# Softmax attention with a router: router steps in the body of the pair's variance, shorter lags between the engines' bodies

**Profile.** How to read it: one execution, slowest core, us unless ns; L and a number is a source line. 1 busy time by engine, 2 the same in 40 slices (tenths; PEclk the granted TensorE clock), 3 DMA queues, 4 the chain that set the end, 5 groups by cost and what they waited for, 6 DMA issues and landing times.

```text
span 630.8 us, 18592 instructions
## 1 busy us (share of the span) xinstructions
PE 584.1 (93%) x5668; PEld 508.3 (81%) x5668; DVE 437.8 (69%) x2138; ACT 417.7 (66%) x1051; POOL 379.9 (60%) x604
## 2 busy tenths in 40 slices
PE   8999999987899979999978999999779998999993
PEld 5889999964688669999966788878568886989993
DVE  2676778975689969999941534443438887898994
ACT  3586887978889547788623454554269983777881
POOL 5556588996067765888851333432303677477886
PEclk8999999999999979999998999999789999999997
DMA  5872000112244583333150000000012445433320
GB/s 138 247 260 65 2 10 27 35 39 97 57 121 137 144 256 91 103 92 94 52 145 1 18 19 19 18 26 18 27 31 79 137 135 140 115 97 91 94 85 24
DMA packets 59485, 53.36 MB, mean 85 GB/s; under 512 B 9371, under 2 KB 53828, under 8 KB 59068
## 3 DMA queue, kind: packets, MB, share of 16 engines
q1 hardware_dynamic: 52442, 35.67, 21.1%
q0 software_dynamic: 5568, 12.96, 6.0%
q10 hardware_dynamic: 1378, 3.55, 1.5%
HBM read 30.81 MB, written 19.83 MB: 80 GB/s over the span
## 4 chain that ended last, share of the span: by engine, by line
PE 59%; DVE 11%; POOL 10%; issue 8%; DMA 4%; ACT 3%; SPq 2%; ACTq 1%; DVEq 1%; POOLq 0%
POOL x_dram L1581 5%; PE wide L1828 5%; PE wide L1801 5%; PE bank L1814 5%; PE wide L667 4%; PE bank L1633 4%; PE wide L158 2%; DMA early<-late 2%; PE wide L711 2%; PE bank L720 2%; PE wide L1644 2%; PE bank L1262 2%; SPq L1244 2%; PE wide L684 2%; POOL rstd L1574 2%
## 5 line engine op out<-in xcount | busy, mean ns | idle before, releaser
L1633 PE MATMUL bank<-zt,late 128*128 128x128 f32 x624 | 85.0, 278 | 2.7 <-DVE room_f L1702 2.6
L1534 POOL DMA_INDIRECT sorted_dram<-rows_e,pos x64 | 64.2, 1003 | 31.8 <-issue 30.6
L1633 PEld LDWEIGHTS bank<-zt,late 128*128 128x128 f32 x624 | 77.0, 193 | 4.3 <-DVE room_f L1702 4.1
L1574 POOL TENSOR_TENSOR rstd<-var_e,half_neg 128x1 f32<-128x1 f32 x78 | 54.5, 699 | 18.0 <-DVE var_e L1711 15.8
L1644 PE MATMUL wide<-late,room_f 128*128 128x128 f32 x416 | 55.1, 275 | 0.0
L1659 ACT ACTIVATE late<-we 128x512 f32 x80 | 50.5, 631 | 6.6 <-issue 2.5
L1527 POOL TENSOR_TENSOR rstd<-var_m,half_neg 128x2 f32<-128x2 f32 x32 | 23.2, 726 | 50.1 <-DVE var_m L1437 49.2
L1776 POOL TENSOR_TENSOR var_m<-mvs,eps 128x4 f32<-128x4 f32 (+1 forms) x20 | 4.0, 199 | 81.6 <-DVE mvs L1902 81.6
L1644 PEld LDWEIGHTS wide<-late,room_f 128*128 128x128 f32 x416 | 50.6, 192 | 0.4 <-issue 0.4
L1581 POOL DMA_INDIRECT out<-xout,dest x39 | 40.3, 1034 | 11.3 <-issue 11.3
L1581 POOL DMA_INDIRECT x_dram<-xout,dest x39 | 40.1, 1029 | 9.0 <-issue 9.0
(11 more groups left out here) (315 smaller groups left out, 1796.9 us busy)
## 6 DMA issues: line engine op xcount, KB each, us to landing
rows_e<-sorted_dram SPq DMA_DIRECT2D x78, 128.5 KB, 2.1
we<-L_ffn_W SPq DMA_DIRECT2D x16, 256.0 KB
early<-late SPq DMA_DIRECT2D x128, 32.0 KB
rows_e<-y_dram SPq DMA_DIRECT2D x32, 128.0 KB
sorted_dram<-L_attn_a_x ACTq DMA_DIRECT2D x2, 1028.0 KB
y_dram<-grams SPq DMA_DIRECT2D x16, 128.0 KB, 1.8
y_dram<-att_t SPq DMA_DIRECT2D x16, 128.0 KB, 1.8
xa<-x_dram SPq DMA_DIRECT2D x3, 640.0 KB, 6.4
```

What stands on the lines that cost most here:

```text
L1534: nc.gpsimd.indirect_dma_start(sorted_dram[n][:, :], bass.IndirectOffsetOnAxis(ap=pos[:, p % 3, t:t + 1], axis=0), pay[:, p % PAYS, t, :], ...
L1574: nc.gpsimd.tensor_tensor(rstd[:, s % 3, 0:1], var_e[:, s % 3, :], half_neg[:, 0:1], ALU.pow).then_inc(g["rstd"], 1)
L1633: last = nc.tensor.matmul(to[:, (m % 2) * P:(m % 2 + 1) * P], we_t[:, c1, m * P:(m + 1) * P], zt[:, c1, 0, 0:P], start=True, stop=True)
```

**Old kernel.**

| what | before |
|---|---|
| time, median of 3 runs | 633.12 us (631.34 to 634.01) |
| the profiled execution | 632.57 us, span 630.8 us |
| granted TensorE clock, mean | 0.969 |
| PE / PEld busy | 584.1 us (93%) / 508.3 us (81%) |
| DVE busy | 437.8 us (69%) |
| ACT busy | 417.7 us (66%) |
| POOL busy | 379.9 us (60%) |
| chain that ended last, by engine | PE 59%, DVE 11%, POOL 10%, issue 8%, DMA 4%, ACT 3% |

**Task.**

```python
def _mha(x, Wqkv, bqkv, Wo, bo):        # H = 4 heads of 32; x is S=16, B=256, D=128
    S, B, _ = x.shape
    qkv = x @ Wqkv.T + bqkv
    q, k, v = jnp.split(qkv, 3, axis=-1)
    ...
    scores = jnp.einsum('bhqd,bhkd->bhqk', q, k) * (1.0 / np.sqrt(hd))
    att = jax.nn.softmax(scores, axis=-1)
    o = jnp.einsum('bhqk,bhkd->bhqd', att, v)
    ...
    return o @ Wo.T + bo

def _moe(x, Wg, W1, b1, W2, b2):        # E = 8 experts, each token goes to one
    logits = xf @ Wg.T
    idx = jnp.argmax(logits, axis=-1)
    ...
y = _layer_norm(x + _mha(x, Wqkv, bqkv, Wo, bo), g1, be1)
z = _layer_norm(y + _moe(y, Wg, W1, b1, W2, b2), g2, be2)

x = x + attn_a(_layernorm(x))
x = x + ffn(_layernorm(x))              # attention_block(0), experts(0)
x = x + attn_b(_layernorm(x))
x = x + ffn(_layernorm(x))              # attention_block(1), experts(1)
```

**Change tried.** In both attention blocks the lags of TensorE's ranking product, output projection and AV product, of ScalarE's two copies behind them and of its normalisation, and of POOL's indirect DMA are lowered by one or two bodies; TensorE's pipeline is two bodies shorter, the others one. VectorE's body holds the same operations in another order: logits, maxima and counts of a pair stand in the body of its variance, sum and reciprocal stand one body later, in that of the product. The removed lines of VectorE's body are those of the listing above and are left out here.

```diff
@@ -1266,11 +1266,11 @@
             last = nc.tensor.matmul(VR[:, t * P:(t + 1) * P], turned_rows(n, 2 * p + t),
                                     wf_qkv[:, 2 * D:], start=True, stop=True)
         last.then_inc(g["vv"], 1)
-    if has(8):
-        p, c = i - 8, (i - 8) % 3
-        if i == PAIRS + 7:
-            spin(pe, AV, 3)
-        elif i >= PAIRS + 5:
+    if has(6):
+        p, c = i - 6, (i - 6) % 3
+        if i == PAIRS + 5:
+            spin(pe, AV, 2)
+        elif i == PAIRS + 4:
             spin(pe, AV, 3 if n else 1)
         elif i > PAIRS and n:
             spin(pe, KB, 2)
@@ -1282,8 +1282,8 @@
                          start=True, stop=False)
         nc.tensor.matmul(RB[:, 0:2 * E], ones[:, :], gone[:, c, :, :].rearrange("p t e -> p (t e)"),
                          start=False, stop=True).then_inc(g["rank"], 1)
-    if has(5):
-        p = i - 5
+    if has(4):
+        p = i - 4
         pe.wait_ge(g["att_t"], o + p + 1)
         after(pe, g["wo_kept"], o + p)
         for t in range(2):
@@ -1308,8 +1308,8 @@
                     last = nc.tensor.matmul(groups[32 * j:32 * j + 32, t, h, :, :], q_x[:, c, at // 16, :, :].rearrange("p s q -> p (s q)"),
                                             k_x[:, c, :, at:at + 16], start=True, stop=True)
         last.then_inc(g["s"], 1)
-    if has(4):
-        p, c = i - 4, (i - 4) % 3
+    if has(3):
+        p, c = i - 3, (i - 3) % 3
         pe.wait_ge(p_in[c], uses(p, 3, 64))
         pe.wait_ge(g["v"], o + p + 1)
         after(pe, g["att_t"], o + p)
@@ -1327,7 +1327,7 @@
     pe.wait_ge(hat_kept, N_A + HATS_FIRST)
     pe.wait_ge(a_s["r2"], PAIRS)
 pe.wait_ge(z_kept, (n + 1) * PAIRS)
-pipeline(pe, PAIRS, 9, 1, body, PAIRS)
+pipeline(pe, PAIRS, 7, 1, body, PAIRS)
 pe.wait_ge(g["centred"], o + PAIRS)
 nc.tensor.matmul(bank[6][:, 0:E], ones[:, :], gone[:, LAST, 1, :], start=True, stop=False)
 nc.tensor.matmul(bank[6][:, 0:E], ones[:, :], hot[:, LAST, 1, :], start=False, stop=True).then_inc(totals, 1)
@@ -1337,8 +1337,8 @@
 g = m_s
 
 def body(i, s, has, lap):
-    if has(6):
-        p = i - 6
+    if has(5):
+        p = i - 5
         act.wait_ge(g["att"], o + p + 1)
         after(act, g["wo"], o + p - 2)
         nc.scalar.activation(att_t[:, p % 3, :], AV[:, 0:256], ACT.Copy).then_inc(g["att_t"], 1)
@@ -1374,8 +1374,8 @@
             rows_h = slice(2 * DM * h, 2 * DM * (h + 1))
             last = nc.scalar.activation(k_x[rows_h, c, h, :], KB[rows_h, 0:256], ACT.Copy, scale=DM ** -0.5)
         last.then_inc(g["k"], 1)
-    if has(7):
-        p = i - 7
+    if has(6):
+        p = i - 6
         c, c3 = p % PAYS, p % 3
         act.wait_ge(g["shift"], o + p + 1)
         if p >= PAYS:
@@ -1385,8 +1385,7 @@
                                         bias=shift[:, c3, t:t + 1], scale=rstd[:, c3, t:t + 1])
         last.then_inc(g["z1"], 1)
     hat_copies(act, *hats_between(n, i - 1))
-pipeline(act, PAIRS, 8, 1, body, PAIRS)
-hat_copies(act, *hats_between(n, PAIRS + 6))
+pipeline(act, PAIRS, 7, 1, body, PAIRS)
 
@on("vector")
def _(dve):
@@ -1394,114 +1393,104 @@
     weight = rank_w[:, :].unsqueeze(1).to_broadcast([P, 2, E])
...
+    q, cq = i - 8, (i - 8) % 3
+    r, cr = i - 11, (i - 11) % 3
     if has(11):
+        dve.wait_ge(g["norm"], 2 * (o + r) + 1)
+        after(dve, g["shift"], o + r - 2)
+        for k in range(2):
+            last = nc.vector.bn_aggr(mvs[:, cr, k, :], stats[:, cr, k, :])
+        last.then_inc(g["norm"], 1)
+    if has(12):
+        p = i - 12
+        early_list(dve, n, 2 * (p - K_SEEN))
+        dve.wait_ge(g["rank"], o + p + 1)
+        if p == K_SEEN:
+            full_counts(dve, n, RB[:, 2 * E:3 * E])
+        nc.vector.tensor_tensor(place[:, :, :], RB[:, 0:2 * E].rearrange("p (t e) -> p t e", t=2),
+                                hot[:, p % 3, :, :], ALU.mult).then_inc(g["placed"], 1)
+    if has(11):
+        dve.wait_ge(g["norm"], 2 * (o + r) + 2)
+        nc.vector.tensor_scalar_add(var_m[:, cr, 0:2], mvs[:, cr, 0:2, 1], EPS).then_inc(g["means"], 1)
+    if has(8):
+        dve.wait_ge(g["exp"], o + q + 1)
+        nc.vector.tensor_reduce(out=sums[:, cq, :], in_=s16[:, cq, :, :], axis=AX.X, op=ALU.add).then_inc(g["sum"], 1)
+    if has(12):
+        p = i - 12
+        dve.wait_ge(g["placed"], o + p + 1)
+        if p >= 3:
+            dve.wait_ge(sorted_[(p - 3) % PAYS], uses(p - 3, PAYS, 32))
+        nc.vector.tensor_reduce(out=pos[:, p % 3, :], in_=place[:, :, :], axis=AX.X,
+                                op=ALU.max).then_inc(g["pos"], 1)
+    if has(11):
+        after(dve, g["hot"], o + r)
+        nc.vector.tensor_tensor(gone[:, cr, 0, :], gone[:, (r - 1) % 3, 1, :], hot[:, (r - 1) % 3, 1, :], ALU.add)
+    if has(8):
+        dve.wait_ge(g["sum"], 2 * (o + q) + 1)
+        nc.vector.reciprocal(inv[:, cq, :], sums[:, cq, :]).then_inc(g["sum"], 1)
+    if has(11):
+        nc.vector.tensor_copy(pay[:, r % PAYS, :, 2 * D:].rearrange("p t a -> p (t a)").bitcast(U32),
+                              token[:, r * 2:(r + 1) * 2])
+    if has(12):
+        early_list(dve, n, 2 * (i - 12 - K_SEEN) + 1)
+    if has(8):
+        if q == 0:
+            dve.wait_ge(k_cleared, 2)
+        dve.wait_ge(g["sum"], 2 * (o + q) + 2)
+        after(dve, g["p_c"], o + q - 2)
+        nc.vector.tensor_tensor(own_half(cq), s16[:, cq, :, :].rearrange("p (a h) k -> p a h k", h=2),
+                                inv[:, cq, :].rearrange("p (a h) -> p a h", h=2).unsqueeze(3)
+                                .to_broadcast([P, HM, 2, 16]), ALU.mult).then_inc(g["prob"], 1)
+    if has(11):
+        dve.wait_ge(g["rstd"], o + r + 1)
+        after(dve, g["seen"], 2 * (o + r) - 1)
+        nc.vector.tensor_tensor(logit[:, :, :], rows_w[:, cr, :, D:], rstd[:, cr, 0:2].unsqueeze(2)
+                                .to_broadcast([P, 2, E]), ALU.mult).then_inc(g["logit"], 1)
+        nc.vector.scalar_tensor_tensor(out=shift[:, cr, 0:2], in0=mvs[:, cr, 0:2, 0], scalar=-1.0, in1=rstd[:, cr, 0:2],
+                                       op0=ALU.mult, op1=ALU.mult).then_inc(g["shift"], 1)
+        dve.wait_ge(g["logit"], 2 * (o + r) + 1)
+        nc.vector.tensor_tensor(logit[:, :, :], logit[:, :, :], wg[:, E:].unsqueeze(1).to_broadcast([P, 2, E]),
+                                ALU.add).then_inc(g["logit"], 1)
+    if has(8):
+        dve.wait_ge(g["prob"], o + q + 1)
+        after(dve, p_in[cq], uses(q, 3, 64) - 64)
+        nc.vector.transpose(p_c[:, cq, :], p_x[:, cq, :, :, :].rearrange("p g a k -> p (g a k)")).then_inc(g["p_c"], 1)
+    if has(11):
+        dve.wait_ge(g["logit"], 2 * (o + r) + 2)
+        nc.vector.tensor_reduce(out=best[:, :], in_=logit[:, :, :], axis=AX.X, op=ALU.max).then_inc(g["best"], 1)
+    if has(10):
+        p = i - 10
         dve.wait_ge(g["wo_kept"], o + p + 1)
+        nc.vector.bn_stats(stats[:, p % 3, 0, :], tmp[:, p % 3, 0, :])
+    if has(11):
+        dve.wait_ge(g["best"], 2 * (o + r) + 1)
+        nc.vector.tensor_tensor(seen[:, :, :], logit[:, :, :], best[:, :].unsqueeze(2).to_broadcast([P, 2, E]),
+                                ALU.is_ge).then_inc(g["seen"], 1)
     if has(7):
         p, c = i - 7, (i - 7) % 3
         dve.wait_ge(g["s"], o + p + 1)
         nc.vector.tensor_reduce(out=mx[:, c, :], in_=scores(p), axis=AX.X, op=ALU.max).then_inc(g["max"], 1)
+    if has(11):
+        dve.wait_ge(g["seen"], 2 * (o + r) + 1)
+        nc.vector.tensor_tensor(seen[:, :, :], seen[:, :, :], weight, ALU.mult).then_inc(g["seen"], 1)
+    if has(10):
+        p = i - 10
+        nc.vector.bn_stats(stats[:, p % 3, 1, :], tmp[:, p % 3, 1, :]).then_inc(g["norm"], 1)
+    if has(11):
+        dve.wait_ge(g["seen"], 2 * (o + r) + 2)
+        nc.vector.tensor_reduce(out=best[:, :], in_=seen[:, :, :], axis=AX.X, op=ALU.max).then_inc(g["best"], 1)
     if has(7):
         p, c = i - 7, (i - 7) % 3
         dve.wait_ge(g["max"], o + p + 1)
         nc.vector.tensor_tensor(s16[:, c, :, :], scores(p), mx[:, c, :].unsqueeze(2).to_broadcast([P, 2 * HM, 16]),
                                 ALU.subtract).then_inc(g["centred"], 1)
     if has(11):
+        dve.wait_ge(g["best"], 2 * (o + r) + 2)
+        nc.vector.tensor_tensor(hot[:, cr, :, :], weight, best[:, :].unsqueeze(2).to_broadcast([P, 2, E]),
+                                ALU.is_equal).then_inc(g["gone0"], 1)
+        dve.wait_ge(g["gone0"], o + r + 1)
+        nc.vector.tensor_tensor(gone[:, cr, 1, :], gone[:, cr, 0, :], hot[:, cr, 0, :],
+                                ALU.add).then_inc(g["hot"], 1)
     if n == 0 and i == PAIRS + 7:
         dve.wait_ge(w_o_in, 16 * (len(loads_o) + 1))
     hat_copies(dve, *hats_between(n, i - 6), of_vector=True)
@@ -1512,7 +1501,7 @@
 nc.vector.memset(hot[:, 2, 1, :], 0.0).then_inc(fold_step, 1)
 nc.vector.tensor_copy(gone[:, 2, 1, :], rooms_row[:, :]).then_inc(fold_step, 1)
 dve.wait_ge(fold_step, 7 + 3 * n)
-pipeline(dve, PAIRS, 14, 1, body, PAIRS)
+pipeline(dve, PAIRS, 13, 1, body, PAIRS)
 
```

(32 more changed lines are left out.)

**Predicted.** ScalarE's order was taken as the bound, a 9.1 us round forced into two bodies. Per block 8 to 11 us more between AV products, 4 to 5 less behind: net 5, 10 for two, 643 us, range 631 to 655.

**After the run.** Change in run time: +3.5%.

| what | before | after |
|---|---|---|
| time, median | 632.23 us (4 runs) | 654.85 us (4 runs) |
| ratio after / before | | 1.0352, 95% interval 1.027 to 1.0434 |
| the profiled execution | 632.57 us, span 630.8 us | 656.48 us, span 654.7 us |
| granted TensorE clock, mean | 0.969 | 0.949 |

A forecast was written before the change was run, and what follows sets the result against it.

The forecast's parts named there:

- ScalarE copies AV of pair p ahead of the exponential of pair p+2, so the round must fit into two bodies.: Attention blocks, ScalarE's in-order list: the round from exponential to copy of AV gets two bodies, where it had three.
- VectorE's work is only reordered: Attention blocks, VectorE's body: same work in another order; the path was said to change through ScalarE's order. No size given.
- The round is 9.1 us, read at the ramp; the body grows to 4.3 to 4.6 us.: First exponential to end of first AV copy, before the change: 9.1 us, against two bodies of 3.74 us.
- Seven rounds of 8.7 to 9.1 us and one gap of 2.5 to 4, 64 to 67 us between first and last AV.: Each attention block, first to last of 16 AV products: 64 to 67 us against 56, so 8 to 11 longer.
- The ranking stands two bodies sooner; of the 10.9 us behind the last AV I take off 4 to 5.: Each block's end, last AV product to last ranking product: 10.9 us shrinks by an estimated 4 to 5 us.
- The way to the other side: Both blocks: transposed probabilities arrive in time, body stays 3.74 us, tails shrink 4 us each: 625 us; faster given 0.14.

**Why the prediction had the direction, and missed the engine and the size.**

**Main cause.** A body is one pass through an engine's list, and a pair's probabilities pass from VectorE's transpose over four DMAs and the AV product back to the transpose of a later pair. The change gives this round two bodies instead of three, and the round takes 9.4 us where two bodies of before took 7.5. The kernel with the change, in which everything behind the transpose stands one body later, took 630.7 us against 634.5 us before (ratio 0.9954), and TensorE never waited for these DMAs. In the changed kernel TensorE waited 40.1 us for them, added up over products and weight loads, against 13.0 us before, and the kernel took 654.85 us.

**"ScalarE copies AV of pair p ahead of the exponential of pair p+2, so the round must fit into two bodies."** The count of two bodies was right, the engine that closes the round was wrong. With the exponential put ahead of the copy of AV the kernel still took 653.5 us. What closes it is the new order of VectorE's body: the sum stands behind the place, which waits for the ranking product, which TensorE issues behind the late AV product; and the transpose stands behind logits that wait for POOL's root. With place and positions behind the transpose and ahead of the logits, and ScalarE's order left alone, the kernel took 639.2 us (ratio 1.0088): of 3.5% lost, 2.6 came back. Freeing ScalarE as well gave 638.25 us, no further gain that can be told from the spread. The two links on VectorE were always cut together, so no run shows what each is worth. The prediction read ScalarE's list and took "VectorE's work is only reordered" for harmless; the reordering was the second half of the cause. It costs nothing by itself: with three bodies in the round the same order ran in 630.7 us.

**"The round is 9.1 us, read at the ramp; the body grows to 4.3 to 4.6 us."** A good size, but taken over another path, and with luck: at its own ramp the changed kernel takes 7.1 us from the first exponential to the end of the first copy of AV, so a single pass of the ramp moves by 2 us. Measured rounds: 9.39 and 9.36 us in the middle; the first 14 AV products stand 4.35 us apart. As the two rounds are made of different steps, no row says what the 0.3 us between 9.1 and 9.39 are. Within the round, the part from the start of the last issue to the AV product is 3.5 us, where 3.14 and 4.32 us had been read. The Trainium skill (Perfetto Trace Analysis, DMA Instruction — HWDGE) says that a DMA instruction's profiled span ends when the sequencer is done, ahead of the completion. The trace agrees: SyncE's four issues take 2.4 us, and the product starts only 3.0 us after their end (202.09 to 205.08). Whoever costs such a round by the issues alone gets under half of it.

**"Seven rounds of 8.7 to 9.1 us and one gap of 2.5 to 4, 64 to 67 us between first and last AV."** It was 69.4 us in the first block and 69.5 in the second, so 13.3 and 11.7 us over before instead of 8 to 11. The seven rounds came nearly as forecast, 62.9 us (9.0 each) and 64.8 us (9.25 each); the gap behind them was 6.5 and 4.7 us. In the first block the twelve gaps in the middle cost 6.9 us more than before (51.7 for 44.8, so 4.31 us a body for 3.73). The rest comes at the ends: 1.6 us in the first gap (4.91 for 3.28, with a granted clock of 0.50 from 162 to 164 us, 1.00 before), and 4.8 us in the last two (12.8 for 8.0). Among the last two TensorE waited 2.57 us for the DMAs, the AV product then took 1.08 us instead of 0.64, and four products of the folding of weights behind it took 3.78 us where four took 1.99 us before. Both go with the lower level of the clock (1.2 instead of 2.4 GHz): the granted clock was 0.50 from 224 to 229 us. The Trainium skill (TensorE: Matmul & The Clock Gate, The HAM clock gate) calls the low clock the default that activity releases. The trace agrees here, as the slow products follow the longest wait of the block; three waits of 1.3 to 1.6 us in the middle were followed by products at full clock. The prediction counted the first and the last pairs like those in the middle.

**"The ranking stands two bodies sooner; of the 10.9 us behind the last AV I take off 4 to 5."** This term failed most clearly: it came to 1.5 us in the first block (9.4 for 10.9) and 1.4 in the second (8.5 for 9.9). The ranking product does stand two bodies earlier in TensorE's list, but the AV product stands one body earlier too (lags of 8 and 4 before, 6 and 3 after). So behind the last AV only one body falls away: three ranking products are left there, where before it was four. The fourth had cost 2.9 us (226.24 to 229.17). Of that the three that are left give 1.4 us back, 9.4 us for 8.0 (218.29 to 226.24), as each body now holds the whole router of its pair, one step after another: the last three ranking products stand 3.6 us apart (232.72 to 239.93), where before they stood 2.9 apart (223.43 to 229.17).

**The sum.** Per block the prediction had +8 to 11 and -4 to 5, net +5. Measured were +13.3 - 1.1 - 1.5 = +10.7 us in the first block. In the second it was +11.7 - 1.4, and 0.8 us more ahead of its first AV product: +11.1. Both terms were off to the same side, each by about 3 us a block, so the forecast held half of what came, and 654.85 us lies at the very edge of the range that ended at 655.

**The way to the other side** (the DMAs arrive in time, 625 us) did not come about. Kept to two bodies, no order that was tried came under the time of before; the best was 638.25 us (ratio 1.0074).

**What to carry to other kernels.**

Before a lag is shortened, look for every loop that runs through it: from an issue, over engines that work in order, back to the same step of a later pair. Divide its length by the bodies it spans and compare with the body; the loop goes through whichever engine's list puts an unrelated wait ahead of the step, so walk the new list of every engine, and not just the one that the pair's own data visits. Moving a step away from one wait can put it behind another, so the same walk is due again for each repair: with place, logits and then positions behind the transpose the kernel took 649.5 us (ratio 1.0203), as the positions now stood behind POOL's root, and with the positions ahead of the logits 639.2 us (1.0088).

When a drain is costed, count the bodies that follow the last costly step, and not those by which the list got shorter: here TensorE's list lost two bodies, and the stretch behind the last AV product only one.

**What the runs showed of the hardware beyond what was expected.**

In the run in which the positions came only behind the logits, the first indirect DMA on POOL started 0.78 us after VectorE had made its positions (190.50 to 191.28). In the changed kernel, where the positions had long been there, it started 0.24 us after the root before it (189.43 to 189.67). In a loop through POOL such a gap counts for as much as the 0.73 us of the root itself; what POOL does in it no view shows.

A wait of 2.57 us on TensorE was followed by work at half clock (granted 0.50 from 224 to 229 us), and the four products behind it took 1.8 us more (3.78 for 1.99), so a late transfer was paid for twice. The length of the wait alone does not decide it. Waits of 1.58, 1.55 and 1.29 us in the middle of the block left the clock at 1.00. One of 1.57 us at its start, behind a stretch in which TensorE was busy for 1.1 of 3 us (158 to 161 us), was followed by a granted clock of 0.50 from 162 to 164 us.
